# A decoder layer on one core: three copies of each intermediate tile, deviations from the total, negative mean on GpSimd, and new orders

## The diff under test

All intermediate tiles get three copies, as do the result tiles and `x1_b`; the input tiles `x_s`, `xT_s` and the tiles `x1` get eight. The negative mean moves from VectorE to GpSimd, and ScalarE squares `total - 256 x`, so that the deviations read the total and not the negative mean; the variance divides by 256 cubed. No residual stays in PSUM. The rounded activations of three sequences are transposed by TensorE instead of six, of thirteen by a transfer instead of ten. All orders of calls, waits and bank numbers are new. The other operations and the engine that does each are the same in number: 64 masks, 64 row maxima, 48 deviations, 12 and 4 normalisations of `x1`, 10 and 6 results, 22 shifts, 9 and 7 `ternary_above`.

```diff
-KV = 6
-XR, X1R, RING = 6, 6, 2
+RING, XR, X1R, KV, X1B, RES = 3, 8, 8, 6, 3, 3
...
-IN_PSUM = ((0, 0, 0, 0, 0, 0, 0, 0, 0, 0, 0, 0, 0, 0, 0, 0),
-           (0, 0, 0, 0, 0, 0, 0, 0, 0, 0, 0, 0, 0, 1, 1, 1),
-           (0, 0, 0, 0, 0, 0, 0, 0, 0, 0, 1, 0, 1, 0, 1, 1))
...
         def residual(n, i):
-            if IN_PSUM[i][n]:
-                return pv(n)[:, :, 0:HD] if i == 1 else heads(p[(ATT, None, FFN)[i][n]][:, 0:DIM])
-            return heads((r1, r2, r3)[i][n % len((r1, r2, r3)[i])][:])
+            return heads((r1, r2, r3)[i][n % RING][:])
...
         @block.gpsimd
             def variance(n, i):
-                nc.gpsimd.tensor_scalar(ve[i][n % RING][:], spread[i][n % RING][:], 1.0 / DIM, LN_EPS, ALU.mult,
+                nc.gpsimd.tensor_scalar(ve[i][n % RING][:], spread[i][n % RING][:], 1.0 / DIM ** 3, LN_EPS, ALU.mult,
                                         ALU.add).then_inc(ve_done[i], 1)
+            def negative_mean(n, i):
+                nc.gpsimd.tensor_scalar(neg[i][n % RING][:], total[i][n % RING][:], -1.0 / DIM, None, ALU.mult
+                                        ).then_inc(neg_done[i], 1)
...
         @block.scalar
             def deviations(n, i):
-                nc.scalar.activation(heads(dev[i][n % RING][:]), residual(n, i), ACT.Square, bias=neg[i][n % RING][:],
-                                     accum_out=spread[i][n % RING][:]).then_inc(var[i], 1)
+                nc.scalar.activation(heads(dev[i][n % RING][:]), residual(n, i), ACT.Square, bias=total[i][n % RING][:],
+                                     scale=-float(DIM), accum_out=spread[i][n % RING][:]).then_inc(var[i], 1)
...
         @block.vector
-            def negative_mean(n, i):
-                nc.vector.tensor_scalar(neg[i][n % RING][:], total[i][n % RING][:], -1.0 / DIM, None, ALU.mult).then_inc(neg_done[i], 1)
...
             dve.wait_ge(ffn, 16)
             add_feed_forward(15)
-            dve.wait_ge(added[2], 16)
-            negative_mean(15, 2)
-            dve.wait_ge(stored[0], 112)
-            dve.wait_ge(rstd_done[2], 15)
+            dve.wait_ge(stored[2], 64)
+            dve.wait_ge(rstd_done[2], 14)
             result(14)
+            dve.wait_ge(stored[1], 64)
+            dve.wait_ge(neg_done[2], 16)
+            result(13)
+            dve.wait_ge(stored[0], 80)
             dve.wait_ge(rstd_done[2], 16)
-            dve.wait_ge(stored[1], 112)
             result(15)
```

More of the change, by code:

```diff
@@ L195, in decoder_layer @@
+        keys_in, vals_in = (
+            [sem(f"{n}{i}") for i in range(6)] for n in ("keys_in", "vals_in"))
+        xT_in, x_in = (
+            [sem(f"{n}{i}") for i in range(8)] for n in ("xT_in", "x_in"))
         block = stack.enter_context(nc.Block())
@@ new lines, in _ @@
+            load_vals(3)
+            load_vals(4)
+            load_x(0)
+            sp.dma_start(idftT_s[:], idftT).then_inc(in_idft, 16)
+            load_xT(4)
+            load_x(1)
+            load_keys(3)
+            sp.dma_start(fw_s[:], ffn_wT).then_inc(in_fw, 16)
+            sp.dma_start(woT_s[:], w_oT).then_inc(in_wo, 16)
+            load_keys(5)
+            load_xT(5)
+            load_x(3)
+            sp.wait_ge(proj, 3)
+            load_xT(10)
+            load_vals(0)
+            load_keys(2)
@@ L253, in _ @@
+            load_xT(6)
+            load_xT(7)
+            load_xT(9)
+            load_vals(1)
+            load_keys(0)
+            sp.wait_ge(proj, 6)
+            load_xT(13)
+            sp.dma_start(pairs_s[:], pairs).then_inc(in_pairs, 16)
+            load_vals(2)
+            sp.wait_ge(added[0], 1)
+            load_x(8)
+            sp.wait_ge(proj, 7)
+            load_xT(14)
+            load_xT(12)
+            load_xT(8)
             sp.wait_ge(x1_b_done, 1)
             transpose_x1_b(0)
-            load_xT(9)
@@ L492, in _ @@
+            pool.wait_ge(ve_done[0], 6)
+            root(6, 0)
+            mask(1, 2)
+            pool.wait_ge(var[0], 7)
             variance(5, 0)
-            mask(1, 0)
-            mask(1, 1)
-            pool.wait_ge(ve_done[0], 6)
+            pool.wait_ge(added[1], 1)
+            negative_mean(0, 1)
+            pool.wait_ge(ve_done[0], 7)
             root(5, 0)
@@ L613, in _ @@
             root(11, 0)
+            pool.wait_ge(added[1], 6)
+            negative_mean(5, 1)
+            pool.wait_ge(added[0], 13)
+            negative_mean(12, 0)
+            pool.wait_ge(var[1], 6)
+            variance(5, 1)
+            pool.wait_ge(ve_done[1], 6)
+            root(5, 1)
+            pool.wait_ge(added[2], 5)
+            negative_mean(4, 2)
+            pool.wait_ge(exps[2], 7)
+            mask(6, 2)
+            pool.wait_ge(exps[1], 7)
+            mask(6, 1)
+            pool.wait_ge(exps[0], 7)
@@ new lines, in _ @@
+            pool.wait_ge(var[2], 5)
+            variance(4, 2)
+            pool.wait_ge(exps[2], 8)
+            mask(7, 2)
+            pool.wait_ge(ve_done[2], 5)
+            root(4, 2)
+            negative_mean(13, 0)
+            pool.wait_ge(var[0], 13)
+            variance(13, 0)
+            pool.wait_ge(var[0], 14)
+            variance(12, 0)
+            y_real(14)
+            pool.wait_ge(ve_done[0], 14)
+            root(12, 0)
+            pool.wait_ge(y_cos, 15)
+            y_imaginary(14)
@@ L625, in _ @@
+            pool.wait_ge(added[1], 7)
+            negative_mean(6, 1)
             pool.wait_ge(exps[1], 9)
             mask(8, 1)
-            variance(4, 2)
-            pool.wait_ge(ve_done[2], 5)
-            root(4, 2)
+            pool.wait_ge(exps[0], 9)
+            mask(8, 0)
+            pool.wait_ge(exps[3], 9)
+            mask(8, 3)
+            pool.wait_ge(straight, 16)
+            y_real(15)
+            pool.wait_ge(var[1], 7)
+            variance(6, 1)
             pool.wait_ge(exps[2], 9)
@@ L646, in _ @@
+            pool.wait_ge(ve_done[1], 8)
+            root(7, 1)
+            negative_mean(7, 1)
+            pool.wait_ge(added[2], 6)
+            negative_mean(5, 2)
+            root(13, 0)
+            pool.wait_ge(exps[2], 10)
+            mask(9, 2)
+            pool.wait_ge(exps[1], 10)
+            mask(9, 1)
             pool.wait_ge(exps[0], 10)
             mask(9, 0)
-            pool.wait_ge(exps[1], 10)
-            mask(9, 1)
-            pool.wait_ge(straight, 16)
-            y_real(15)
@@ L661, in _ @@
+            root(14, 0)
             pool.wait_ge(var[2], 6)
             variance(5, 2)
+            pool.wait_ge(ve_done[2], 6)
+            root(5, 2)
+            pool.wait_ge(var[1], 9)
+            variance(8, 1)
+            negative_mean(14, 0)
+            pool.wait_ge(ve_done[1], 9)
+            root(8, 1)
+            pool.wait_ge(exps[0], 11)
+            mask(10, 0)
+            pool.wait_ge(exps[3], 11)
+            mask(10, 3)
+            pool.wait_ge(x2_done, 9)
+            ternary_above(8)
@@ L693, in _ @@
+            root(6, 2)
+            negative_mean(15, 0)
+            negative_mean(6, 2)
             variance(15, 0)
@@ L695, in _ @@
             root(15, 0)
-            root(6, 2)
+            pool.wait_ge(added[1], 10)
+            negative_mean(9, 1)
+            pool.wait_ge(exps[1], 12)
+            mask(11, 1)
+            pool.wait_ge(exps[3], 12)
+            mask(11, 3)
+            pool.wait_ge(exps[2], 12)
+            mask(11, 2)
+            pool.wait_ge(added[2], 8)
+            negative_mean(7, 2)
+            pool.wait_ge(exps[0], 12)
+            mask(11, 0)
             pool.wait_ge(var[1], 10)
+            variance(10, 1)
+            negative_mean(10, 1)
+            pool.wait_ge(var[1], 11)
             variance(9, 1)
-            pool.wait_ge(ve_done[1], 10)
+            pool.wait_ge(added[2], 9)
+            negative_mean(8, 2)
+            pool.wait_ge(ve_done[1], 11)
             root(9, 1)
+            pool.wait_ge(var[2], 8)
+            variance(8, 2)
+            pool.wait_ge(ve_done[2], 8)
+            root(8, 2)
             pool.wait_ge(exps[3], 13)
@@ L772, in _ @@
             root(15, 1)
+            root(10, 2)
             pool.wait_ge(var[2], 13)
@@ L917, in _ @@
             pe.wait_ge(warm_ready, 1)
-            busy(4, 5)
+            busy(0, 5)
             pe.wait_ge(in_first, 16)
@@ new lines, in _ @@
+            pe.wait_ge(vals_in[1], 16)
+            pe.wait_ge(masked[0], 2)
+            pe.wait_ge(maxed[2], 3)
+            weigh(1, 0)
+            pe.wait_ge(masked[3], 2)
+            weigh(1, 3)
+            weigh(1, 1)
+            pe.wait_ge(masked[2], 2)
+            weigh(1, 2)
+            pe.wait_ge(keys_in[3], 16)
+            pe.wait_ge(x1T_b_in[0], 32)
+            pe.wait_ge(maxed[0], 3)
+            approximate(3)
+            pe.wait_ge(maxed[3], 3)
+            transpose_x1(2)
@@ L1065, in _ @@
+            cumulate(9)
+            pe.wait_ge(xT_in[2], 32)
+            pe.wait_ge(yT_copied, 8)
+            project(10)
+            pe.wait_ge(x1T_copied, 3)
```

(297 more changed lines are left out.)

2464 lines of the change are left out of this document (1081 added, 1383 removed).

## The computation

```python
def decoder(x, ctx):                                  # (16, 128, 256) each
    # 1: attention in the frequency domain of each head (16 heads of 16)
    qf  = l2_normalize(fft(heads(x @ W_q.T)))
    kvf = cumsum(l2_normalize(fft(heads(x @ W_kv.T))), axis=tokens)
    x = layernorm(x + ifft(qf * kvf).real @ W_o.T)
    # 2: causal attention, keys = values = ctx, 16 heads of 16
    s = causal(heads(x) @ heads(ctx).T / sqrt(16))
    x = layernorm(x + softmax(s) @ heads(ctx))
    # 3: feed-forward with ternary activations and weights
    xq = where(x > .33, .5, where(x < -.33, -.5, 0))
    return layernorm(x + xq @ (ternary(weight) + rram_variation).T)

def layernorm(x):                                     # over 256 features
    m = mean(x); return (x - m) / sqrt(mean((x - m)**2) + 1e-5)
```

## The kernel as it stood

| | before |
|---|---|
| median of three runs | 151.88 us (151.87 to 153.0) |
| span of the profiled execution | 150.8 us |
| busy TensorE, VectorE | 134.4 us (89%), 132.4 us (88%) |
| busy ScalarE, GpSimd | 115.8 us (77%), 100.6 us (67%) |
| chain that ended last, by engine | PE 50%, DVE 18%, POOL 13%, ACT 9%, issue 6% |
| granted TensorE clock | full through nearly all of the span |

### One profiled run, no edit

The page is one execution under the profiler, slowest core; times in us unless marked ns, Lnnn a source line. Parts: engine busy times, 40 slices in busy tenths (PEclk is TensorE's granted clock), DMA queues, the critical chain, the costliest instruction groups (busy, mean ns, idle before and its releaser), DMA issues.

```text
span 150.8 us, 4766 instructions
## 1 busy us (share of the span) xinstructions
PE 134.4 (89%) x1737; PEld 91.3 (61%) x1737; DVE 132.4 (88%) x421; ACT 115.8 (77%) x319; POOL 100.6 (67%) x212
## 2 busy tenths in 40 slices
PE   6999999999997999999999989998998988996440
PEld 1955747465763547775685756775676766664230
DVE  0228999999988899998999999999999999999972
ACT  3245656767894587979998999979999899978940
POOL 4020262518854657758889789799989899998542
PEclk9999999999999999999999999999999999999997
DMA  4889944150279305542283137856576962102222
GB/s 145 242 266 325 286 166 110 38 137 2 56 204 208 99 0 152 151 137 58 58 238 91 35 63 152 261 127 179 120 236 108 125 172 57 35 4 70 76 71 70
DMA packets 24713, 19.33 MB, mean 128 GB/s; under 512 B 13169, under 2 KB 20209, under 8 KB 24689
## 3 DMA queue, kind: packets, MB, share of 16 engines
q1 hardware_dynamic: 24400, 18.76, 47.3%
q10 hardware_dynamic: 288, 0.26, 0.5%
HBM read 14.16 MB, written 2.10 MB: 108 GB/s over the span
## 4 chain that ended last, share of the span: by engine, by line
PE 50%; DVE 18%; POOL 13%; ACT 9%; issue 6%; DMA 2%; POOLq 0%
PE banks L839 11%; DVE x L2131 7%; PE banks L886 6%; PE banks L859 6%; PE banks L893 6%; POOL probs L419 5%; ACT probs L1486 4%; PE banks L845 4%; PE banks L913 4%; POOL rstd L413 4%; PE banks L876 3%; PE banks L900 3%; POOL ve L408 2%; PE banks L869 2%; PE banks L800 2%
## 5 line engine op out<-in xcount | busy, mean ns | idle before, releaser
L419 POOL TENSOR_SCALAR_AFFINE_SELECT probs<-probs 128x512 f32<-128x512 f32 x64 | 41.1, 661 | 8.0 <-ACT probs L1486 7.4
L2131 DVE TENSOR_REDUCE x<-banks 128x4 f32<-128x512 f32 x64 | 41.7, 679 | 2.2 <-PE banks L869 2.1
L1486 ACT ACTIVATE probs<-banks 128x512 f32<-128x512 f32 x64 | 34.9, 602 | 3.9 <-PE banks L886 3.6
L413 POOL TENSOR_TENSOR rstd<-ve,power 128x1 f32<-128x1 f32 x48 | 27.8, 583 | 2.8
L839 PE MATMUL banks<-w_in,xT_s 128*128 128x512 f32 x60 | 28.4, 601 | 0.0
L1504 ACT ACTIVATE dev<-r,neg 128x256 f32<-128x256 f32 x41 | 21.0, 515 | 2.4 <-DVE neg L2104 2.4
L893 PE MATMUL banks<-probs,vals 128*32 128x128 f32 x512 | 19.5, 278 | 0.7 <-ACT probs L1486 0.3
L886 PE MATMUL banks<-x1T,keys 32*128 32x128 f32 x512 | 18.8, 283 | 1.1 <-ACT yT_s L1474 0.4
L886 PEld LDWEIGHTS banks<-x1T,keys 32*128 32x128 f32 x512 | 15.7, 186 | 5.8 <-DVE x L2131 2.3
L408 POOL TENSOR_SCALAR ve<-spread 128x1 f32<-128x1 f32 x48 | 10.2, 213 | 13.1 <-ACT dev L1504 9.9
L859 PE MATMUL banks<-w_out,yT_s 128*128 128x256 f32 x64 | 17.1, 389 | 0.0
(11 more groups left out here) (87 smaller groups left out, 254.1 us busy)
## 6 DMA issues: line engine op xcount, KB each, us to landing
keys<-ctxK SPq DMA_DIRECT2D x16, 256.0 KB, 4.1
vals<-ctxV SPq DMA_DIRECT2D x16, 256.0 KB, 3.6
xT_s<-xT SPq DMA_DIRECT2D x16, 128.0 KB, 3.2
x_s<-x SPq DMA_DIRECT2D x16, 128.0 KB, 3.3
out<-res SPq DMA_DIRECT2D x16, 128.0 KB, 2.5
fv_s<-ffn_vT SPq DMA_DIRECT2D x1, 256.0 KB, 3.7
woT_s<-w_oT SPq DMA_DIRECT2D x1, 256.0 KB, 4.1
fw_s<-ffn_wT SPq DMA_DIRECT2D x1, 256.0 KB, 4.8
```

Source lines behind the costliest of these rows:

```text
L413: nc.gpsimd.tensor_tensor(rstd[i][n % RING][:], ve[i][n % RING][:], power[:], ALU.pow).then_inc(rstd_done[i], 1)
L419: nc.gpsimd.affine_select(out=part, in_=part, compare_op=ALU.is_ge, fill=0.0, base=0, pattern=[[0, GH], [1, TOK]], channel_multiplier=-1). ...
L1486: nc.scalar.activation(probs[n % RING][:, c, :, :].rearrange("p g q -> p (g q)"), p[SCORES[n][c]][:], ACT.Exp, scale=HD ** -0.5).then_inc( ...
L2131: nc.vector.tensor_reduce(x1[n % X1R][:, c::GH, HD], p[APPROX[n][c]][:].rearrange("p (h k) -> p h k", h=GH), AX.X, ALU.max, negate=True).t ...
```

## A guess before measuring

No single engine bounds the kernel; VectorE comes closest from 80 to 135 us. Of 4.0 us saved there 2 us is kept, plus 1 us in the drain: 151.9 - 3 = 148.9 us, range 145.5 to 152.8 us.

## Timing with the edit

Run time went up by 5.9%.

The changed kernel takes 161.25 us (median of five runs, 160.6 to 161.46), the kernel before 151.88 us (five runs): a ratio of 1.0588, 95% interval 1.0533 to 1.0643, slower by 9 us. The profiled execution took 160.6 us, its span 158.8 us.

A forecast was written before the change was run, and what follows sets the result against it.

The forecast's parts named there:

- New bank numbers: Across the kernel: new bank numbers were counted as nothing, along with the residuals leaving PSUM and three transposes leaving TensorE.
- the residuals that leave PSUM: Eight residuals leaving PSUM were counted as costing or saving nothing.
- 28 negative means of 0.142 us leave VectorE's path, 4.0 us: From 80 to 135 us: about 28 of 48 negative means leave VectorE, saving 4.0 us, of which 2 us was kept.
- GpSimd gets 10.2 us more, about 111 us: On GpSimd: 48 negative means at 213 ns add 10.2 us, about 111 us in all, still below TensorE and VectorE.
- VectorE is relieved of the negative means: On VectorE, whole kernel: 48 negative means of 142 ns are taken away, 6.6 us of its 132.4 us busy time.
- ScalarE no longer waits for the negative mean: On ScalarE: deviations stop waiting for negative means, waits that cost 2.4 us ahead of the 41 larger deviations.
- The drain loses a hop and the steps of two tiles overlap, 1 us: Last 16 us: one hop fewer between sum and deviations, and the third copy overlaps two tiles' steps, saving 1 us.
- The way to the other side that the prediction named: From 100 to 135 us: GpSimd becomes the limit behind its masks, adding about 2 us, 154 us; slower by over 1%: 0.18.

## Looking back

### Why the prediction was wrong

The main cause of the loss is the new orders of calls with their bank numbers. With the negative mean back on VectorE the changed kernel still took 1.049 of the time before; with three copies of outT back on ScalarE as well, 1.035 (1.025 to 1.044); and the old orders with all the new tiles and with the deviations from the total took 0.998 (0.992 to 1.004). Between the last two stand the orders, the banks, the use of the third copy and three transposes that went from TensorE to a transfer; these were not separated from one another.

In the trace the changed kernel loses its time in two places. The scores of sequence 5 come behind other sequences' work in TensorE's list, their last exponential ends at 86.3 instead of 79.0 us, and no mask runs between 75.8 and 85.3 us. The last mask of sequence 4 is 0.5 us late, that of sequence 5 6.4 us and that of sequence 15 5.7 us, and VectorE, busy 53.6 of 55 us from 80 to 135 us before, is busy for 50.3. The drain behind the last mask then takes 16.3 instead of 13.9 us. With the negative mean and the three copies of outT both put back, the step between sequences 4 and 5 stays (0.1 us early, then 5.6 us late), 5.2 us are left of it at the last mask, and the span is 5.9 us longer than before.

- New bank numbers "I count as nothing", and no term at all for the new orders: this step failed, and decided the sign. The prediction summed the work of each engine and took it that the new lists would keep the engines as full as the old ones did. The engines run their lists in order, so a call that stands too early holds back all behind it: GpSimd stood idle for 3.38 us at a negative mean whose sum was not there yet, and the scores of sequence 5 ended at 83.8 instead of 75.0 us. Of its other terms at nothing, the residuals that leave PSUM (seven, not eight) cost nothing that shows: the 0.998 includes them.
- 28 negative means of 0.142 us leave VectorE's path, 4.0 us: mis-sized. In the trace 22 of the 48, not 28, begin between 80 and 135 us. And a record of 142 ns overlaps its neighbours. In the trace of the kernel before, the negative mean at 137.45 us starts before the operation ahead of it ends (137.24 + 0.28 = 137.52), and the next one starts 60 ns later. VectorE's timeline of the kernel before (start us, us):

```profile
137.24 0.28 DVE L2122 TENSOR_SCALAR above<-x 128x256 bf16<-128x256 f32 x1
137.45 0.14 DVE L2104 TENSOR_SCALAR neg<-total 128x1 f32<-128x1 f32 x1
137.51 0.41 DVE L2092 SCALAR_TENSOR_TENSOR banks<-banks,x 128x256 f32<-128x256 f32 x1
```

  Counted without overlap, each from the end of the operation ahead of it, the 48 take 3.4 us of VectorE, 71 ns each, half of what was reckoned for them; 22 of them make 1.6 us instead of 4.0.
- GpSimd gets 10.2 us more, about 111 us: right in kind, a little small; 48 of 249 ns are 11.8 us, and GpSimd was busy for 113.3 us. Its records hardly overlap (11.2 us counted in the same way), so 3.4 us on one engine were bought with 11.2 us on the other.
- VectorE is relieved of the negative means: its busy time did not fall. Three copies of outT, which the prediction had overlooked, brought it 2.0 us, and the 16 ternary operations rose from 7.2 to 8.5 us. In all it went from 132.4 to 134.5 us.
- ScalarE no longer waits for the negative mean: so it was, and ScalarE waited for the residual sums instead: 9.7 us ahead of the deviations, where the two groups of before had 2.4 and 1.1 us.
- The drain loses a hop and the steps of two tiles overlap, 1 us: the drain behind the last mask grew by 2.4 us. VectorE entered it with work left over: 14.40 us busy from 135 to 151 us, against 11.85. From 142.7 to 147.6 us the chain that ended last runs through GpSimd's list, its variances, roots and negative means, and behind that TensorE worked at the lower clock. With the negative mean and the copies of outT put back the drain took 14.7 us.
- The way to the other side that the prediction named, GpSimd's queue behind its masks (154 us), was the right mechanism for the negative mean alone, at too low a price: moved in the old orders, with the deviations from the total (which alone took 0.993 of the time), it cost 4.75% (3.2 to 6.3), because masks came later, the last by 7.9 us, and TensorE waited for them for 8.2 instead of 1.1 us. In the changed kernel it isn't the main cause: with the negative mean back on VectorE it still took 160.27 us.

### What to carry to other kernels

Where several engines are each busy for 85% and more and run their lists in order, a sum of busy times says little about a new order, as here; ask first where each stage's calls now stand, and look for stretches in which a busy engine's main operation is missing altogether. Price an operation that changes engines by the time that it adds on each, without overlap, and by what waits behind it in the new queue. When undoing a part gives nothing back, that doesn't prove the part harmless: here the negative mean on GpSimd cost 4.75% alone and, on top of the orders, about 1% that isn't clear of zero.

### What the hardware showed that was not expected

VectorE's ternary operations, which read two tiles of SBUF, wait for a mask on GpSimd. In the changed kernel, VectorE's ternary operation at 85.37 us takes 0.84 us beside masks that began at 85.30, while the sum at 86.78 us, with one input in PSUM, takes its usual 0.41 us beside the same row of masks:

```profile
85.37 0.84 DVE L2235 SCALAR_TENSOR_TENSOR xq<-x,above 128x256 bf16<-128x256 f32 x1
...
86.78 0.41 DVE L2211 SCALAR_TENSOR_TENSOR r<-x,banks 128x256 f32<-128x256 f32 x1
```

```profile
85.30 2.00 POOL L421 TENSOR_SCALAR_AFFINE_SELECT probs<-probs 128x512 f32<-128x512 f32 x3
```

Four of the 16 ternary operations took 0.83 to 0.85 us in the changed kernel, all of them beside masks; before, the longest took 0.73 us and 13 took 0.41 to 0.44. Each of these four, and the one of 0.73 us, ended 0.28 us after the end of the mask that was running when it began, so its length says how much of that mask was left. The Trainium skill, "SBUF — State Buffer", section "Who interferes with whom", says that a VectorE instruction with two SBUF inputs contends with a GpSimd instruction that reads SBUF and that the later one blocks; the trace agrees, with 0.84 against 0.41 us.

From 148 us on the granted clock was 0.50 (1.2 GHz, the lower level); it fell between 147 and 148 us, while TensorE waited for 1.79 us for a ternary tile. Six feed-forward products then took 1.46 us, in the kernel before 0.83 us at the full clock. TensorE's timeline of the changed kernel, then of the kernel before:

```profile
148.20 0.73 PE L1031 MATMUL banks<-ident_b,xq 128*128 128x128 bf16 x4 [1.79 <-DVE xq L2235]
149.07 1.46 PE L1038 MATMUL banks<-w_ffn,xqT_s 128*128 128x256 bf16 x6
...
150.73 2.77 PE L1038 MATMUL banks<-w_ffn,xqT_s 128*128 128x256 bf16 x12
```

```profile
143.33 0.83 PE L913 MATMUL banks<-w_ffn,xqT_s 128*128 128x256 bf16 x6 [0.48 <-ACT xqT_s L1495]
```

By an estimate from these rows the lower clock cost this execution about 1.7 us of its drain: 1.46 + 2.77 us for 18 products, against three times 0.83. It isn't the main cause of the loss: 5.7 of the 8.0 us were lost by the last mask, at 142.5 us, with the clock at 1.00 until then. And of the changed kernel's runs, the one with the lowest mean clock (0.964) had the shortest span, 158.8 us, and the one with the highest (0.983) had 159.6 us.
